# State-space scan with its output turned to channels on the partitions, decay rows through DRAM, and gate, skip and squares once per 512 columns

**Profiler page.** How to read it: one execution, slowest core, us unless ns; L and a number is a source line. 1 busy time by engine, 2 the same in 40 slices (tenths; PEclk the granted TensorE clock), 3 DMA queues, 4 the chain that set the end, 5 groups by cost and what they waited for, 6 DMA issues and landing times. The chain is left out here.

```text
span 2389.7 us, 65338 instructions; the slowest of 8 cores (2369.2 to 2389.7 us)
## 1 busy us (share of the span) xinstructions
PE 2153.2 (90%) x28051; PEld 1905.1 (80%) x28051; DVE 2165.6 (91%) x3134; ACT 1861.5 (78%) x2608; POOL 382.6 (16%) x407
## 2 busy tenths in 40 slices
PE   4099999999999999999999999965799999969999
PEld 4099999999999999999999999964566666644465
DVE  6899999999999999999999999967799999975266
ACT  5399999999999999999999999855466666643122
POOL 0000000100100010010001001002477777720000
PEclk8599999999999999999999999985699999989999
DMA  8565666666666666665765656013000000049500
GB/s 258 170 195 184 207 196 192 208 196 189 211 195 198 202 195 197 204 193 194 209 194 195 207 190 189 2 38 124 0 1 1 1 1 1 1 129 318 187 4 6
DMA packets 125707, 345.43 MB, mean 145 GB/s; under 512 B 12949, under 2 KB 39829, under 8 KB 124138
## 3 DMA queue, kind: packets, MB, share of 16 engines
q1 hardware_dynamic: 122538, 339.72, 45.4%
q10 hardware_dynamic: 2880, 1.52, 0.3%
HBM read 336.35 MB, written 4.85 MB: 143 GB/s over the span
## 5 line engine op out<-in xcount | busy, mean ns | idle before, releaser
L697 ACT ACTIVATE att_side<-gat_left,gat_right 128x1024 fp8e4<-128x1024 f32 x1320 | 1385.6, 1138 | 34.6 <-DVE att_sel L791 33.7
L811 PE MATMUL att_ps_v<-gat_vals,att_sel 128*128 128x132 f16 x16384 | 1134.0, 221 | 101.9 <-DVE att_sel L791 90.9
L811 PEld LDWEIGHTS att_ps_v<-gat_vals,att_sel 128*128 128x128 fp8e4 x16384 | 999.2, 97 | 114.2 <-DVE att_sel L791 103.1
L819 PE MATMUL att_ps_v<-gat_vals,gat_mask 128*128 128x132 f16 x8192 | 697.5, 220 | 0.0
L791 DVE TENSOR_TENSOR att_sel<-att_side,gat_mask 128x1024 uint32<-128x1024 uint32 x512 | 629.1, 1232 | 12.1 <-issue 3.3
L819 PEld LDWEIGHTS att_ps_v<-gat_vals,gat_mask 128*128 128x128 fp8e4 x8192 | 536.3, 96 | 0.0
L775 DVE TENSOR_SCALAR att_side<-gat_left,att_neg_right 128x1024 uint8<-128x1024 f32 x728 | 523.4, 753 | 0.0
L150 DVE TENSOR_SCALAR gat_mask<-gat_adjr 128x2048 uint8<-128x2048 f32 (+1 forms) x273 | 317.6, 1164 | 19.2 <-DMA gat_adjr<-in_adj_w_dram 13.3
L141 POOL TENSOR_TENSOR gat_adjr<-gat_adjr,gat_ident 128x128 f32<-128x128 f32 x64 | 62.7, 983 | 1427.3 <-DMA gat_adjr<-in_adj_w_dram 1427.1
L935 DVE SCALAR_TENSOR_TENSOR ssm_cv<-ssm_raw,ssm_cw,ssm_cv 128x512 f32<-128x512 f32 x144 | 153.0, 1064 | 4.9 <-ACT ssm_raw L922 3.1
L1739 ACT ACTIVATE gnn_th<-gnn_ps_h 128x512 f32<-128x512 f32 (+1 forms) x48 | 28.6, 596 | 96.7 <-PE gnn_ps_h L1944 94.0
(11 more groups left out here) (289 smaller groups left out, 2228.6 us busy)
## 6 DMA issues: line engine op xcount, KB each, us to landing
gat_adjr<-in_adj_w_dram SPq DMA_DIRECT2D x512, 512.0 KB, 5.0
gnn_adjr<-in_adj_own_dram SPq DMA_DIRECT2D x16, 2048.0 KB, 14.9
gat_left<-left_t SPq DMA_DIRECT2D x120, 128.0 KB, 5.7
gat_mask<-in_x_dram SPq DMA_DIRECT2D x4, 1024.0 KB, 12.4
att_d<-att_att SPq DMA_DIRECT2D x8, 512.0 KB, 5.4
rows_xr<-in_x_dram SPq DMA_DIRECT2D x4, 1024.0 KB, 11.9
gnn_w<-in_w_t_dram SPq DMA_DIRECT2D x2, 1364.0 KB
gat_left<-left_t ACTq DMA_DIRECT2D x8, 128.0 KB, 8.8
```

Source lines behind the costliest of these rows:

```text
L697: op = nc.scalar.activation(side[:, step % SIDE_RING, hh, j % ST, :], left[:, run % 2, hh, :], ACT.Sigmoid, bias=right[:, t, h:h + 1], sca ...
L811: nc.tensor.matmul(ps[:, b, hh * HC:(hh + 1) * HC], sel[:, step % SEL_RING, hh, i, b * P:(b + 1) * P].bitcast(F8), vals[:, k * ST + i, pai ...
L819: return nc.tensor.matmul(ps[:, b, 0:COLS].rearrange("p (h x) -> p h x", h=HP)[:, :, HC // 2:HC], masks.place(mask, w * NT + t).squeeze(1) ...
```

**Old kernel.**

- time, median of 3 runs: 2388.76 us (2388.39 to 2399.81)
- span of the profiled execution (slowest core): 2389.7 us
- busy share of the span: PE 90%, VectorE (DVE) 91%, ScalarE (ACT) 78%, GpSimd (POOL) 16%
- stages, about: attention to 1600 us, preparation to 1700, scan to 2110, then propagation and experts

**Computes.**

```python
zxbcdt = x @ W_in
z, xBC, dt = jnp.split(zxbcdt, [D_INNER, D_INNER + CONV_DIM], axis=-1)
xBC = jax.nn.silu(conv)                      # causal, 4 taps
dt = jax.nn.softplus(dt + dt_bias)
dA = jnp.einsum('bclh,h->bhcl', dtc, A)
A_cum = jnp.cumsum(dA, axis=-1)
Lmat = jnp.exp(segsum(dA))
xdt = xh * dtc[..., None]
Y_diag = jnp.einsum('bcln,bcsn,bhcls,bcshp->bclhp', Cc, Bc, Lmat, xdt)
decay_states = jnp.exp(A_cum[..., -1:] - A_cum)
states = jnp.einsum('bcln,bhcl,bclhp->bchpn', Bc, decay_states, xdt)
chunk_decay = jnp.exp(A_cum[..., -1])
# h = h * chunk_decay + states, chunk by chunk; prevs are the states before
Y_off = jnp.einsum('bcln,bchpn,bhcl->bclhp', Cc, prevs, jnp.exp(A_cum))
Y = (Y_diag + Y_off + xh * D[:, None]).reshape(Bsz, L, D_INNER)
Y = Y * jax.nn.silu(z)
Y = Y * jax.lax.rsqrt(jnp.mean(Y * Y, axis=-1, keepdims=True) + EPS) * norm_w
out = Y @ W_out
return out @ W_lin + b_lin
```

**Change tried.** Three things change in the Mamba-2 block. (1) The cumulative sums of da and their exponents are turned to rows in the preparation stage, written to DRAM, and read back tile by tile, broadcast over the partitions, through a ring of four buffers; the exponents of the segments come from a Relu of differences on ScalarE. (2) The output has channels on the partitions: the part of the tile and the part of the state (with the C columns scaled by the decay on VectorE) are summed in the same PSUM region, and nothing is turned back. (3) Skip, gate and squares are made per block of 512 columns; the sums of squares are taken on TensorE with a column of ones. In the preparation, work of the first block's convolution is moved behind da.

```diff
+            sp.dma_start(crow[:, u, :], cum_d[0, rows, :].rearrange("h l -> (h l)").partition_broadcast(P)
+                         ).then_inc(segment_in[u], 16)
+            sp.dma_start(erow[:, u, :], cum_d[1, rows, :].rearrange("h l -> (h l)").partition_broadcast(S)
+                         ).then_inc(segment_in[u], 16)
...
+                    for v in range(2):
+                        act.wait_ge(cum_ready, v + 2)
+                        act.dma_start(cum_d[v, :, :].rearrange("(s r) l -> r s l", s=2), cumt[:, v, :, :]
+                                      ).then_inc(cum_out, 16)
...
-                        nc.gpsimd.tensor_tensor(dal[:, i % 2, :, :],
-                                                da[:, i, :].unsqueeze(2).to_broadcast([P, HM, P]),
-                                                after[:, :].unsqueeze(1).to_broadcast([P, HM, P]),
-                                                ALU.mult).then_inc(sem["dal_ready"], 1)
...
-                        nc.gpsimd.tensor_tensor(heads(xd[:, p, :]), rows, per_head(dskip[:, :]),
-                                                ALU.mult).then_inc(sem["xd_ready"], 1)
...
-                        nc.scalar.activation(ex[:, p, :, :].rearrange("p h l -> p (h l)"), ps_e[:, :],
-                                             ACT.Exp).then_inc(sem["exp_done"], 1)
+                        for h in range(HM):
+                            op = nc.scalar.activation(ex[:, i % 2, h, :], crow[:, i % SEG_RING, h * P:(h + 1) * P],
+                                                      ACT.Relu, bias=cum[:, i * HM + h:i * HM + h + 1], scale=-1.0)
+                        op.then_inc(sem["gap_ready"], 1)
+
+                    def take_exponents(i):
+                        act.wait_ge(sem["gap_ready"], i + 1)
+                        flat = ex[:, i % 2, :, :].rearrange("p h l -> p (h l)")
+                        nc.scalar.activation(flat, flat, ACT.Exp, scale=-1.0).then_inc(sem["exp_done"], 1)
...
-                        for h in range(HM):
-                            cols = slice(h * PM, (h + 1) * PM)
-                            op = nc.scalar.activation(y[:, p, cols], ps_y[:, p, DI + h * PM:DI + (h + 1) * PM], ACT.Copy,
-                                                      scale=decay[:, 0, q, h:h + 1])
-                        op.then_inc(sem["off_ready"], 1)
...
+                        nc.vector.tensor_tensor(cd[:, i % 2, :, :], erow[:, u, :].rearrange("p (h l) -> p h l", h=HM),
+                                                ct[:, n % 2, cols].unsqueeze(1).to_broadcast([S, HM, P]),
+                                                ALU.mult).then_inc(sem["cd_ready"], 1)
...
-                        nc.vector.tensor_tensor(yy, yy, ps_y[:, p, 0:DI], ALU.add).then_inc(sem["chain_y"], 1)
...
-                        nc.vector.tensor_tensor(yy, yy, xd[:, p, :], ALU.add).then_inc(sem["chain_y"], 1)
...
-                        nc.vector.tensor_tensor(yy, yy, zs[:, p, :], ALU.mult).then_inc(sem["y_ready"], 1)
+                        nc.vector.scalar_tensor_tensor(out=y[:, m % 2, g, :], in0=xs[:, m % 2, g, :],
+                                                       scalar=dskip[:, g:g + 1], in1=ps_y[:, m % 2, g, :],
+                                                       op0=ALU.mult, op1=ALU.add).then_inc(sem["skipped"], 1)
...
+                        nc.vector.tensor_tensor(yy, yy, zs[:, g, :], ALU.mult).then_inc(sem["y_ready"], 1)
...
                     for q in range(NT):
                         if q + 1 < NT:
-                            prepare(q + 1)
-                        between = [step for n, g in due(q, 1) for step in convolve(dve, n, g)]
-                        between += [lambda n=n, g=g: silu(dve, n, g) for n, g in due(q, 2)]
-                        work_off(q, between)
+                            mask_products(q + 1)
+                        add_state(q)
+                        tap()
+                        if n >= 1 and r < 2:
+                            add_skip(n - 1, r)
+                        if q + 1 < NT:
+                            make_mixing(q + 1)
+                            decay_columns(q + 1)
+                        tap()
+                        if n >= 1 and r >= 2:
+                            apply_gate(n - 1, r - 2)
+                        for m, g in z_due(q - 1):
+                            make_gate(m, g)
...
-                        for g in range(2):
-                            op = nc.tensor.transpose(ps_g[:, P + g * P:P + (g + 1) * P],
-                                                     y[:, r % 2, g * P:(g + 1) * P], ident[:, :])
-                        op.then_inc(sem["yt_ps"], 1)
...
                         pe.wait_ge(sem["mx_ready"], q + 1)
                         for h in range(HM):
-                            op = nc.tensor.matmul(ps_y[:, p, h * PM:(h + 1) * PM], mx[:, p, h, :],
-                                                  xdt[:, p, h * PM:(h + 1) * PM], start=True, stop=True)
-                        op.then_inc(sem["yd_ps"], 1)
+                            nc.tensor.matmul(sums(h), xdt[:, p, h * PM:(h + 1) * PM], mx[:, p, h, :],
+                                             start=True, stop=False)
+                        pe.wait_ge(sem["cd_ready"], q + 1)
+                        for h in range(HM):
+                            op = nc.tensor.matmul(sums(h), hs[:, p, h * PM:(h + 1) * PM], cd[:, p, h, :],
+                                                  start=False, stop=True)
+                        op.then_inc(sem["y_ps"], 1)
...
                     for q in range(NT):
...
+                        for m, g in z_due(q - 1):
+                            take_gate(m, g)
+                        if q + 2 < NT:
+                            take_gaps(q + 2)
                         if q + 1 < NT:
-                            prepare(q + 1)
...
+                            take_rows(q + 1)
```

More of the change, by code:

```diff
@@ L872, in mamba_layer @@
         cb = k.sb("cb", [P, 3])
-        dskip = k.sb("dskip", [P, HM])
+        dskip = k.sb("dskip", [P, 2])
+        one = k.sb("one", [P, 1])
         ident = k.sb("ident", [P, P])
         upto = k.sb("upto", [P, P])
-        after = k.sb("after", [P, P])
         dt = k.sb("dt", [P, NT, HM])
-        da = k.sb("da", [P, NT, HM])
-        decay = k.sb("decay", [P, 3, NT, HM])
+        cum = k.sb("cum", [P, NT * HM])
+        decay = k.sb("decay", [P, 2, NT, HM])
+        crow = k.sb("crow", [P, SEG_RING, HM * P])
+        erow = k.sb("erow", [S, SEG_RING, HM * P])
         HALO = TAPS - 1
@@ L984, in mamba_layer @@
             ones = s.sb("ones", [P, P])
+            after = s.sb("after", [P, P])
+            da = s.sb("da", [P, NT, HM])
+            cumt = s.sb("cumt", [P, 2, 2, P])
             brow = s.sb("brow", [P, C])
@@ L1098, in _ @@
                     nc.scalar.activation(al[:, :], al[:, :], ACT.Exp).then_inc(exps, 1)
-                    for g in range(G):
-                        tanh(act, 0, g)
                     act.wait_ge(arg_ready, 1)
                     nc.scalar.activation(f[:, 2, :, :], f[:, 1, :, :], ACT.Exp, scale=-1.0).then_inc(exps, 1)
+                    tanh(act, 0, 0)
                     act.wait_ge(arg_ready, 2)
@@ L1157, in _ @@
                     dve.wait_ge(sem["cleared"], 2)
-                    for g in range(G):
-                        for step in convolve(dve, 0, g):
-                            step()
+                    for step in convolve(dve, 0, 0):
+                        step()
                     v, a, e, w, lw, z = (f[:, i, :, :] for i in range(6))
@@ L1186, in _ @@
                                             ALU.mult).then_inc(da_ready, 1)
-                    silu(dve, 0, 2)
+                    for step in convolve(dve, 0, 1):
+                        step()
+                    for step in convolve(dve, 0, 2):
+                        step()
+                    for g in range(G):
+                        silu(dve, 0, g)
                     dve.wait_ge(late_in, 16 * LATE)
@@ L1239, in mamba_layer, with place, out_landed, out_read @@
             xdec = s.sb("xdec", [P, 2, DI])
-            xd = s.sb("xd", [P, 2, DI])
             hd = s.sb("hd", [S, DI])
[L1242 to L1253, removed]
+            zt = s.sb("zt", [P, BLK])
+            zs = s.sb("zs", [P, 2, BLK])
+            y = s.sb("y", [P, 2, 2, BLK])
+            sq = s.sb("sq", [P, 2, BLK])
+            ps_y = s.ps("y", [P, 2, 2, BLK])
+            ps_v = s.ps("v", [P, BLK])
+            ps_a = s.ps("a", [P, BLK])
+            STATE_AT = P
+            OUT_AT, SS_AT = DI + S, DI + S + C
             def heads(v):
                 return v.rearrange("p (h d) -> p h d", h=HM)
+            def place(q):
+                return q // TB, q % TB, slice(q % TB * P, (q % TB + 1) * P)
+            def out_landed(engine, q):
+                if q >= 2 * TB:
+                    engine.wait_ge(sem["out_ps"], q - 2 * TB + 1)
+                    if q % TB == 1:
```

(22 more changed lines are left out.)

411 lines of the change are left out of this document (244 added, 167 removed).

**Effect.** Change in run time: +6.3%.

The changed kernel takes 2547.35 us (median of 4 runs, 2536.49 to 2580.14) against 2390.59 us of the kernel before (4 runs): the ratio is 1.0629, with a 95% interval of 1.0592 to 1.0665. By the medians it is slower by some 157 us. The profiled execution, one of the three, has a span of 2535.4 us against 2389.7.

A forecast was written before the change was run, and what follows sets the result against it. VectorE was taken to bound the scan, busy 98.47 of 100 us. 32 us saved in 64 tiles, less 10 for the DRAM trips and the work after the last tile, gave 22 off 2388.76: 2366 us, range 2338 to 2392.

The forecast's parts named there:

- PE and ScalarE gain about what they lose and stay below VectorE: In the scan: PE, busy 93.70 of 100 us, and ScalarE, 65.70, keep about their work, below VectorE's 98.47.
- VectorE's relief: In the scan: less disturbance between GpSimd and VectorE in SBUF takes 0.5 us off a tile, 32 us in 64 tiles.
- the new decay columns: In the scan: VectorE gains 512 columns of decay work a tile, counted at 0.68 us undisturbed.
- Going to DRAM and back before the first tile: Before the scan: two trips of decay rows, about 11 us, partly hidden behind convolution work, cost 5 us net.
- The work behind the last tile: After the scan: the last block's skip, gate, squares and output come after the last tile, about 5 us.
- The way to a slower kernel that was named: In the scan: ScalarE's gap operations delay the row copy; this chain sets 6.7 us a tile, about 2412 us; slower: 0.17.

**Why the prediction was wrong.**

The forecast was 2366 us, faster by 1%, since VectorE was the limit of the scan and loses work. Measured were 2547.35 us, slower by 6.3% (ratio 1.0629, 1.0592 to 1.0665).

The main cause of the outcome is the clock that TensorE was granted in the scan. It was 0.97 of full speed and became 0.57 to 0.62, that is mostly 1.2 GHz in place of 2.4, and the scan, from its first to its last tile, became 137.6 us longer (408.1 to 545.7), nearly all of the 145.7 by which the profiled spans differ. That the time follows the clock is shown twice. When matmuls that nothing reads were added to the changed kernel, its clock rose from 0.57-0.60 to 0.87-0.90 over the scan and its time fell from 2547 to 2474 us, though TensorE had more to do. And in one execution of a variant (zeros padding the narrow weights, the gate made first on VectorE, fewer useless matmuls), in which all cores ran the same instructions, five cores had a clock of 0.95 to 0.99 in the scan and took 2403 to 2416 us, three had 0.82 to 0.85 and took 2443 to 2453.

Step by step:

- "PE and ScalarE gain about what they lose and stay below VectorE" is the step that failed. PE's (TensorE's) list hardly changed in length, 528 instructions for 15.4 tiles before (34 a tile) and 375 for 11.5 now (33), and its busy share stayed near 93 of 100 us. But that list was measured at 0.97 and ran at about 0.6: a projection of 512 columns takes 1.13 us at the one level and 2.07 at the other. PE passed VectorE as the limit; VectorE idled 38 us of 100. The prediction put the clock at nothing: it took it as given, though PE's share before, 93.70 of 100 us, was one at the full clock with little to spare, and the edit added waits, narrower weights and one-column matmuls to just this engine.
- What goes ahead of a fall: in nearly all cases a stretch in which PE waits or streams little. That this is what takes the clock down is a reading of the order of events, not shown. In the trace of the changed kernel PE waited up to 3.4 us, 15 times, for the PSUM bank that the gate of z holds, because z now takes turns with the projections in two banks. Nine of its ten falls from 1720 to 2080 us came behind a wait, the tenth right behind the sums of squares. Making the gate first on VectorE removed this wait and 62 us (2485 us, clock 0.71 to 0.75), but a wait for GpSimd of 36.7 us in all came up in its place and the falls stayed as many, so fewer waits isn't the account of that gain. With useless matmuls in the waits, and PE busy 100%, the clock fell behind 7 of 10 groups of the 16 one-column instructions for the sums of squares; with half as many useless matmuls, behind 10 of 10 groups on one core and behind none of 12 on another. Leaving three quarters of the sums out of the changed kernel saved no more than their own work (2502 us, clock 0.59 to 0.63).
- How long it stays down is where the two kernels differ most. Over 1720 to 2080 us the kernel before had 6 falls of about 3.5 us, the changed one 10, of 11 to 69 us (29 us on average); after one of them PE was busy 39 of 40 us in a row with the clock at 0.50. What raised the clock shortened the falls and didn't make them fewer: 12 us on average with the weights padded, 16 with the gate first, 6 with the useless matmuls alone, and 11 to 17 falls in each. Filling the 64-column weights up with zeros to 128, which changes neither the result nor the streamed columns, brought the clock to 0.76 to 0.86 over the scan and the time to 2473 us, although PE still waited for the gate. Halving the weights' columns in three groups of matmuls of the kernel before, where no wait of PE from 1740 to 2100 us is longer than 0.9 us, cost nothing: 2387 us at 0.97 to 1.00. So narrow weights alone don't bring the falls; they go with slow returns. How the width acts on the return isn't settled by these runs; padding and the early gate together gave 2482 us, no more than one of them.
- VectorE's relief: right in kind, and about right in size where the pace is comparable. Forecast was 0.5 us a tile. At the slow pace of the changed kernel its work fell from 6.4 us to 5.3 (a tap of the convolution from 1059 ns to 871, the skip from 1113 ns on 256 columns to 733 on 512). On the core that had the full clock in the variant named above it was busy 306.19 of 360 us at 6.9 us a tile, that is 5.8 to 5.9 us a tile, 0.5 less than before: taps took 855 ns there, but the new decay columns 891, where 680 had been counted. Nothing of the relief reached the end of the kernel, since PE had become the limit.
- Going to DRAM and back before the first tile: 5 us forecast, the first tile came 3.7 us later. The work behind the last tile: 5 us forecast, 6.0 measured. Both came out near.
- The way to a slower kernel that was named, the chain from the gap operations over the row copy to GpSimd and the state product, isn't it: in the changed kernel PE hardly waited for GpSimd. The wait came up only in the variant with the gate made first, with 36.7 us.

At the full clock the forecast would, by an estimate, not have been far off. On the core of the variant that had 1.00 from 1800 to 2100 us, the scan took 2123.0 - 1690.0 = 433.0 us with 368 matmul instructions that nothing reads. Eight instructions of that shape took 1.06 us, so they are about 49 us, and without them the scan would be about 384 us against 408.1 if nothing else came to limit it: less the 3.7 and 6.0 us around the scan, some 14 us off the kernel where 22 had been forecast. That kernel, the changed one at the full clock without useless work, wasn't reached.

The Trainium skill, "TensorE: Matmul & The Clock Gate", section "What's actually happening", says that "the default state is throttled, and activity releases the throttle". Read with the busy share alone, that rule has a scan with PE 91 to 94% busy keep the full clock. The trace agrees that a wait goes ahead of falls (2.74 us, then 1.13 us became 2.07), and disagrees that being busy is enough to come back (39 of 40 us busy at 0.50). The Trainium skill, "Trainium Kernel Development and Optimization", section "Performance Expectations", calls matmul busy time a bad metric for how close a kernel is to roofline, because matmuls are pipelined. This case agrees that it is a bad metric, and here the clock is what spoils it: about 93 of 100 us busy stood for 528 instructions at a clock of 0.97 and for about 370 at about 0.6.

**What to carry to other kernels.**

Where TensorE is near the limit, read its busy share together with the granted clock and ask of an edit not only what work it adds for TensorE, but whether it adds waits, one-column matmuls or weights that fill half of the array; a change that unloads another engine can lose more by the clock than it gains. After an edit, compare the clock of the stage before looking for a new wait. Cheap tests are to add matmuls that nothing reads and to compare cores of one execution: if more work makes it faster, the clock is at work.

**What the runs showed of the hardware.**

- Cores with the same instructions in the same execution were granted different clocks for hundreds of us: 0.82 against 0.99 over 1720 to 2080 us, 50 us of time between them.
- PE busy throughout didn't bring the clock back at once: 39 of 40 us busy at 0.50 in the changed kernel, while the kernel before was back at 1.00 after about 3.5 us in each of six falls.
- Padding weights with zeros can pay: the kernel with 64-column weights filled up to 128 was 74 us faster, with the same streamed columns and twice the weights' columns to load.
- Sixteen matmul instructions with one streamed column and 128x128 weights took 1.84 us at 2.4 GHz. In one execution the clock fell behind 10 of 10 such groups on one core and behind none of 12 on another, with the same instructions.
